# First layer's experts from resident weights with copies per tile, second layer's transposes moved

### What is the reference?

```python
x = _layernorm(x + _L0_attn_ref(x, ...))        # gated linear attention
x = _layernorm(x + _L0_xattn_ref(x, ctx_768, ...))
x = _layernorm(x + _L0_ffn_ref(x, Wg, W1, W2, W3))
x = _layernorm(x + _L1_attn_ref(x, ...))        # window of 128 to each side
x = _layernorm(x + _L1_xattn_ref(x, ctx_768, ...))
x = _layernorm(x + _L1_ffn_ref(x, gate_w, w1, b1, w2, b2))

# _L0_ffn_ref: the best 2 of 8 experts per token, H = 512
top_vals, top_idx = jax.lax.top_k(x @ Wg, 2)
weights = softmax(top_vals) put at top_idx
for e in range(8):
    u, v = x @ W1[e], x @ W2[e]                 # 256 -> 512
    out += ((u * sigmoid(u) * v) @ W3[e]) * weights[..., e]

# _L1_ffn_ref: the best 2 of 8, cap = 320 rows per expert; fuller experts give nothing
h = silu(buf @ w1[e] + b1[e]); y = h @ w2[e] + b2[e]
```

### Which lines change?

The first layer's weights are loaded once per expert, eight loads, in the order of first use, into eight blocks of the arena, four of them once the last cross attention's residual of one stream is done and four after the other's. For each tile ScalarE (W1 and W3) and VectorE (W2) read the block's number into a register and copy that third of the weights into one working set, from which TensorE multiplies; each third is overwritten once the tile before has been multiplied with it. VectorE also works out the order of first use and the table of blocks. ScalarE and VectorE wait for the last stores of the layer before the first copy. In the second layer the transposes for expert e + 1 go between the first and the second product of expert e.

```diff
-WBUFS = 3
+WORDS = 3072
+BLOCKS = (2, 3, 4, 0, 7, 8, 9, 5)
+EARLY_BLOCKS = 4
+WORK, ROWS = 6, 1
...
-        w0t, slots0, experts1 = [], [], []
-        for k in range(WBUFS):
-            w0t.append(type("Weights", (), place(arena, COMMON + 3072 * k, COMMON + REGION, [
-                ("all", (3072,)), ])))
-            w0t[k].w1, w0t[k].w2, w0t[k].w3 = (view(arena, COMMON + 3072 * k + o, d) for o, d in
-                                               ((0, (KC, FH)), (1024, (KC, FH)), (2048, (MC, D))))
+        slots0, experts1 = [], []
+        work = place(arena, WORDS * WORK, WORDS * (WORK + 1), [("w1", (KC, FH)), ("w2", (KC, FH)), ("w3", (MC, D))])
         x0t = [sb(f"x0t{k}", [P, D]) for k in range(XBUFS)]
-        y0t = [view(arena, 2 * COMMON + REGION + D * k, (D,)) for k in range(XBUFS)]
+        y0t = [view(arena, WORDS * 10 + D * k, (D,)) for k in range(XBUFS)]
...
-            def load_weights(j):
-                sp.wait_ge(S("table"), 2 if j >= SURE else 1)
-                e = sp.value_load(table_i[0:1, j:j + 1], min_val=0, max_val=E - 1)
-                sp.dma_start(w0t[j % WBUFS].all, dram["m0_w"][bass.ds(e, 1), :, :].rearrange("e p a -> (e p) a")
-                             ).then_inc(S(f"t_w{j % WBUFS}"), 16)
-
             sp.wait_ge(S("h_res0"), X0.at(PAIRS))
             sp.wait_ge(S("placed"), 1)
-            for j in range(WBUFS):
-                load_weights(j)
+            sp.wait_ge(S("table"), 1)
+            for k, blk in enumerate(BLOCKS):
+                if k == EARLY_BLOCKS:
+                    sp.wait_ge(S("h_res1"), X0.at(PAIRS))
+                e = sp.value_load(first_i[0:1, k:k + 1], min_val=0, max_val=E - 1)
+                sp.dma_start(arena[:, WORDS * blk:WORDS * (blk + 1)], dram["m0_w"][bass.ds(e, 1), :, :].rearrange("e p a -> (e p) a")
+                             ).then_inc(S(f"landed{k}"), 16)
             for p in range(2):
                 send(p, PAIRS - 1, 0)
-            later = [n for n, _ in attn_items("s1") + attn_items("x1")]
-            for j in range(TILES0 - 2):
-                if j + WBUFS < TILES0:
-                    sp.wait_ge(S("t_y"), j + 1)
-                    load_weights(j + WBUFS)
-                if later:
-                    load_weight(sp, later.pop(0), "c_weights")
+            sp.wait_ge(S("t_y"), 1)
+            for n, _ in attn_items("s1") + attn_items("x1"):
+                load_weight(sp, n, "c_weights")
...
+            def weights0(j, part, used, signal):
+
+                if j < E:
+                    act.wait_ge(S(f"landed{j}"), 16)
+                if j:
+                    act.wait_ge(S(used), j)
+                act.wait_ge(S("table"), 3 if j >= SURE else 2)
+                blk = act.value_load(block_i[0:1, j:j + 1], min_val=0, max_val=max(BLOCKS))
+                nc.scalar.activation(arena[:, WORDS * WORK + 1024 * part:WORDS * WORK + 1024 * (part + 1)],
+                                     arena[:, bass.ds(blk * WORDS + 1024 * part, 1024)], ACT.Copy).then_inc(S(signal), 1)
+
+            act.wait_ge(S("store"), B)
+            weights0(0, 0, "t_u", "t_c1")
+            weights0(0, 2, "t_y", "t_c3")
             for j in range(TILES0):
                 gate0(j)
+                if j + 1 < TILES0:
+                    weights0(j + 1, 0, "t_u", "t_c1")
                 if j:
                     outputs0(j - 1)
+                    weights0(j, 2, "t_y", "t_c3")
...
+            def uses():
+
+                here, cum, after, rest = (present[:, k, :] for k in range(4))
+                link(v.tensor_scalar(here, whole[:, 0:E], 0.0, None, ALU.is_gt))
+                link(v.tensor_tensor_scan(cum, ones[:, 0:E], here, 0.0, ALU.mult, ALU.add))
+                link(v.scalar_tensor_tensor(out=after, in0=expert_no[:, :], scalar=cum[:, E - 1:E], in1=cum, op0=ALU.add, op1=ALU.subtract))
+                link(v.scalar_tensor_tensor(out=rest, in0=cum, scalar=-1.0, in1=after, op0=ALU.add, op1=ALU.subtract))
+                link(v.tensor_tensor(rest, rest, here, ALU.mult))
+                link(v.tensor_tensor(after, after, rest, ALU.add))
+                link(v.tensor_tensor(turn_of[:, :, :], after.unsqueeze(1).broadcast_to([P, E, E]),
+                                     expert_no[:, :].unsqueeze(2).broadcast_to([P, E, E]), ALU.is_equal))
+                link(v.tensor_tensor(turn_e[:, :, :], turn_of[:, :, :], expert_no[:, :].unsqueeze(1).broadcast_to([P, E, E]), ALU.mult))
+                link(v.tensor_reduce(first_use[:, :], turn_e[:, :, :], axis=AX.X, op=ALU.add))
+                v.tensor_copy(first_i[:, :], first_use[:, :]).then_inc(S("table"), 1)
+
+            def places():
+
+                link(v.tensor_tensor(turn_e[:, :, :], turn_of[:, :, :], blocks[:, :].unsqueeze(2).broadcast_to([P, E, E]), ALU.mult))
+                link(v.tensor_reduce(block_of[:, :], turn_e[:, :, :].rearrange("p s e -> p e s"), axis=AX.X, op=ALU.add))
+                link(v.tensor_tensor(step[:, 0:E - 1], block_of[:, 1:E], block_of[:, 0:E - 1], ALU.subtract))
+
+            def block_table(first, last):
 
                 n = last - first
-                mine, row, own, no = table[:, 0, 0:n], table[:, 1, 0:n], owned[:, 0:n, :], tile_no[:, 0:n]
+                own = own_step[:, 0:n, :]
+                link(v.tensor_tensor(own, own, step[:, :].unsqueeze(1).broadcast_to([P, n, E]), ALU.mult))
+                link(v.tensor_reduce(block_no[:, 0:n], own, axis=AX.X, op=ALU.add))
+                v.tensor_scalar(block_i[:, first:last], block_no[:, 0:n], block_of[:, 0:1], None, ALU.add).then_inc(S("table"), 1)
...
+                uses()
+                owners(0, SURE, sure[:, 1:E + 1], None)
+
+            def blocks_early():
+
+                places()
+                block_table(0, SURE)
...
+            def weights0(j):
+
+                if j < E:
+                    dve.wait_ge(S(f"landed{j}"), 16)
+                if j:
+                    dve.wait_ge(S("t_v"), j)
+                blk = dve.value_load(block_i[0:1, j:j + 1], min_val=0, max_val=max(BLOCKS))
+                v.tensor_copy(arena[:, WORDS * WORK + 1024:WORDS * WORK + 2048], arena[:, bass.ds(blk * WORDS + 1024, 1024)]
+                              ).then_inc(S("t_c2"), 1)
+
+            for p in range(2):
+                dve.wait_ge(S(f"logits{p}"), PAIRS)
+            dve.wait_ge(S("store"), B)
             turned0(0)
+            weights0(0)
             for j in range(TILES0):
                 if j + 1 < TILES0:
                     turned0(j + 1)
                 hidden0(j)
+                if j + 1 < TILES0:
+                    weights0(j + 1)
...
+                pe.wait_ge(S("t_c3"), j + 1)
                 for m in range(MC):
-                    ins = mm(bank(1, 3)[:, 0:D], slots0[p].hT[:, m, :], w0t[j % WBUFS].w3[:, m, :], start=(m == 0), stop=(m == MC - 1))
+                    ins = mm(bank(1, 3)[:, 0:D], slots0[p].hT[:, m, :], work["w3"][:, m, :], start=(m == 0), stop=(m == MC - 1))
                 ins.then_inc(S("t_y"), 1)
 
             turn0(0)
             for j in range(TILES0):
-                p, w = j % 2, w0t[j % WBUFS]
-                pe.wait_ge(S(f"t_w{j % WBUFS}"), 16 * (j // WBUFS + 1))
+                p = j % 2
+                pe.wait_ge(S("t_c1"), j + 1)
                 pe.wait_ge(S("t_xT"), j + 1)
-                hidden0(j, w.w1, bank(p, 1), "t_u")
+                hidden0(j, work["w1"], bank(p, 1), "t_u")
                 if j + 1 < TILES0:
                     turn0(j + 1)
                 if j > 1:
                     pe.wait_ge(S("t_h"), j - 1)
-                hidden0(j, w.w2, bank(p, 2), "t_v")
+                pe.wait_ge(S("t_c2"), j + 1)
+                hidden0(j, work["w2"], bank(p, 2), "t_v")
...
                 b = experts1[e % XBUFS]
-                if e + 1 < E:
-                    turn1(e + 1)
                 pe.wait_ge(S(f"t_w{e % XBUFS}"), weights_at(e))
                 pe.wait_ge(S("e_xT"), e + 1)
                 if e:
@@ -1707,6 +1780,8 @@
                         ins = mm(ps[:, 2 + m, 0:CAP], b.w1[:, k, m * P:(m + 1) * P], xT1[:, k, CAP * e:CAP * (e + 1)],
                                  start=(k == 0), stop=(k == KC - 1))
                     ins.then_inc(S("e_u"), 1)
+                if e + 1 < E:
+                    turn1(e + 1)
                 pe.wait_ge(S("e_h"), KC * (e + 1))
```

More of the change, by code:

```diff
@@ L165, in first_layer @@
                           {"split": [("hots",), ("table",)], "tout": [("place",)], "onT": [("raw",)], "wo": [("turned",)],
-                           "res": [("index",)], "rstd": [("gather",)]} if last else {})
+                           "res": [("index",), ("blocks",)], "rstd": [("gather",)]} if last else {})
         if n + 1 < PAIRS:
@@ L240, in build_program @@
         row_up = sb("row_up", [P, 1])
+        expert_no = sb("expert_no", [P, E])
+        blocks = sb("blocks", [P, E])
         nobody = sb("nobody", [P, TILES0])
@@ L244, in build_program @@
```

(58 more changed lines are left out.)

### What does the profiler show before the change?

The page is one execution under the profiler, slowest core; times in us unless marked ns, Lnnn a source line. Parts: engine busy times, 40 slices in busy tenths (PEclk is TensorE's granted clock), DMA queues, the critical chain, the costliest instruction groups (busy, mean ns, idle before and its releaser), DMA issues.

```text
span 1230.6 us, 20125 instructions
## 1 busy us (share of the span) xinstructions
PE 996.6 (81%) x8596; PEld 747.1 (61%) x8596; DVE 579.0 (47%) x1328; ACT 356.5 (29%) x491; POOL 229.2 (19%) x234
## 2 busy tenths in 40 slices
PE   6889889889888888878875798988879888974860
PEld 3656656756767777777774565756556575643540
DVE  2544545546773421111113826565673668554217
ACT  2433444344241121111110153252405324231112
POOL 0310310300402323232221000101100010103542
PEclk9899989989987999999997998999999899995985
DMA  6016115015006877777662000200100010005425
GB/s 173 2 39 201 39 39 180 1 39 180 1 2 252 302 291 276 280 275 261 246 255 85 1 2 5 69 2 5 39 32 2 5 35 2 2 1 162 133 90 197
DMA packets 68266, 129.23 MB, mean 105 GB/s; under 512 B 12801, under 2 KB 57745, under 8 KB 63185
## 3 DMA queue, kind: packets, MB, share of 16 engines
q1 hardware_dynamic: 57856, 109.91, 26.3%
q0 software_dynamic: 5664, 15.47, 3.4%
q10 hardware_dynamic: 4656, 2.56, 0.8%
HBM read 94.50 MB, written 33.42 MB: 104 GB/s over the span
## 4 chain that ended last, share of the span: by engine, by line
PE 52%; DVE 22%; DMA 13%; ACT 7%; issue 3%; POOL 2%; SPq 1%; ACTq 0%; POOLq 0%; DVEq 0%
DMA sb_arena<-in_m_w 11%; PE ps L1641 7%; PE ps L1329 6%; DVE sb_arena L798 6%; PE ps L1457 5%; ACT sb_arena L597 5%; PE ps L1523 5%; PE ps L1432 4%; DVE sb_arena L802 3%; PE ps L1651 3%; PE ps L1576 3%; PE ps L1479 2%; PE ps L1715 2%; PE ps L1707 2%; DVE sb_arena L770 2%
## 5 line engine op out<-in xcount | busy, mean ns | idle before, releaser
L1641 PE MATMUL ps<-sb_arena 128*128 128x128 f32 x1248 | 159.7, 283 | 41.1 <-DMA sb_arena<-in_m_w 40.4
L1641 PEld LDWEIGHTS ps<-sb_arena 128*128 128x128 f32 x1248 | 149.5, 196 | 54.6 <-DMA sb_arena<-in_m_w 53.6
L1219 POOL TENSOR_TENSOR sb_arena<-sb_arena,sb_neghalf 128x2 f32<-128x2 f32 x40 | 30.5, 762 | 578.7 <-DVE sb_arena L764 578.7
L597 ACT ACTIVATE sb_arena<-ps 77x2048 f32<-77x2048 f32 (+1 forms) x64 | 118.1, 1874 | 49.6 <-PE ps L1414 36.8
L1329 PE MATMUL ps<-sb_arena,sb_wreg 128*128 128x256 f32 (+1 forms) x512 | 108.1, 364 | 4.6 <-issue 3.8
L1329 PEld LDWEIGHTS ps<-sb_arena,sb_wreg 128*128 128x128 f32 (+1 forms) x512 | 89.4, 196 | 19.8 <-issue 8.3
L1432 PE MATMUL ps<-sb_arena 32*77 32x256 f32 (+1 forms) x1024 | 84.0, 453 | 10.6 <-ACT sb_arena L597 7.8
L1117 DVE COPY sb_arena<-ps 128x256 f32<-128x256 f32 x39 | 16.5, 424 | 156.4 <-PE ps L1635 156.4
L1651 PE MATMUL ps<-sb_arena 128*128 128x256 f32 x312 | 73.9, 380 | 0.6 <-ACT sb_arena L693 0.6
L1278 POOL DMA_INDIRECT outs<-sb_arena,sb_idx x39 | 38.4, 985 | 192.6 <-ACT sb_arena L693 192.6
L798 DVE TENSOR_REDUCE sb_arena<-ps 128x8 f32<-128x2048 f32 x32 | 70.7, 2281 | 3.5 <-PE ps L1386 3.5
(11 more groups left out here) (230 smaller groups left out, 1721.0 us busy)
## 6 DMA issues: line engine op xcount, KB each, us to landing
sb_arena<-in_m_w SPq DMA_DIRECT2D x39, 1536.0 KB
sent<-sb_xres SPq DMA_DIRECT2D x32, 256.0 KB, 3.0
sb_arena<-outs SPq DMA_DIRECT2D x16, 512.0 KB, 5.6
outs<-sb_zeros SPq DMA_DIRECT2D x4, 1664.0 KB, 9.7
sent<-sb_zeros SPq DMA_DIRECT2D x2, 2560.0 KB, 13.7
sb_arena<-in_m_w SPq DMA_DIRECT2D x16, 256.0 KB
early<-sb_xres SPq DMA_DIRECT2D x12, 256.0 KB, 2.9
sb_arena<-in_xT SPq DMA_DIRECT2D x8, 256.0 KB, 3.4
```

The lines of the kernel that those rows point to most:

```text
L597: nc.scalar.activation(dst, src, ACT.Exp).then_inc(S(f"h_PT{p}"), 1)
L1219: g.tensor_tensor(b.rstd, b.var, neghalf[:, 0:NT], ALU.pow).then_inc(S(f"{n}_rstd{p}"), 1)
L1641: ins = mm(to[:, m * P:(m + 1) * P], w[:, k, m * P:(m + 1) * P], slots0[j % 2].xT[:, k, :], start=(k == 0), stop=(k == KC - 1))
```

### How long did it take before?

| | |
|---|---|
| median of 3 runs | 1237.05 us |
| the profiled execution | 1232.22 us, span 1230.6 us |
| PE / DVE / ACT / POOL busy | 81% / 47% / 29% / 19% of the span |
| granted TensorE clock, mean | 0.928 |
| moved by DMA | 129.23 MB, mean 105 GB/s |
| load of an expert's weights, first layer | 39 times, 1536 KB each |
| TensorE's tiles of the first layer's experts | about 381 to 653 us of the span |
| the second layer's experts | up to about 1191 us of the span |

### Faster or slower?

Change in run time: -3.3%.

The changed kernel takes 1188.95 us (median of 4 runs, 1184.33 to 1192.25); the kernel before, measured again beside it, 1233.2 us. The ratio is 0.9667, with a 95% interval of 0.9624 to 0.971: 44 us less (36 to 46 by the interval), where 34 were forecast (1203 after 1237).

A forecast was written before the change was run, and what follows sets the result against it. The prediction took TensorE's 40.4 us wait for the first layer's expert weights as the limit, with TensorE running back to back once it was removed. 40.4 - 9 gave 31 us; 1237 - 31 - 3 = 1203 us, between 1192 and 1220.

The forecast's parts named there:

- this wait: First layer's expert tiles: TensorE stood still 40.4 us for weights; eight loads instead of 39 remove it after eight tiles.
- The copies fit beneath TensorE: First layer's tiles: first third there after 2.3 us, needed after 3.75; second takes about 2.5, needed after 4.0.
- The fear that a read could cost 2.5 us: ScalarE's register reads in the tiles: 8.0 us per tile, kernel about 1277 us; slower by over 2% given 0.05.
- The 9 us taken back: First layer's tiles: three losses of 3 us each set against the 40.4 us, leaving a net 31 us.
- a later first tile: Before the first layer's tiles: longer tables on VectorE and waits for the stores delay the first tile, 3 us.
- the pace at which the eight loads land: First eight tiles of the first layer: the eight loads land at about these tiles' pace, costing 3 us.
- late routing on VectorE that holds up copies: First layer's tiles: late routing on VectorE holds up the copy in a few tiles, 3 us.
- The term that was mis-sized: First layer's tiles: TensorE's work for a tile takes 5.80 us, against 7.11 us for a 1.5 MB load.
- the transposes moved between an expert's two products: Second layer's experts: they cover the last Silu, 0.54 us, seven times, less one exposed copy: 3 us gained.

### Why was the prediction right, and which steps were off?

**The main cause.** The gain is that TensorE no longer waits for the first layer's expert weights: 40.4 us of waiting in 29 stops before, none after, and the tiles of these experts went from 271.9 to 229.5 us. The prediction named this wait, and its removal, and was right in both; its 1203 us for the kernel stand against 1188.95. It did not ask why the wait was there. The 39 loads were not too much for the queues. With three buffers, a load was issued only once the outputs of the tile three before were done; 0.7 us of SyncE and 7 us of DMA had then to pass before a product that TensorE was ready for after 5.5 us. With a fourth buffer, and the rows gathered eight tiles ahead, the kernel before does all its 39 loads, makes no copy, and takes 1185.49 us (ratio 0.9604, 0.9533 to 0.9675), as fast as the changed kernel's 1188.95 (0.9667, 0.9624 to 0.971). The queues moved 262 GB/s over the tiles before, and 323 in that kernel. The Trainium skill, in "DMA: Bandwidth & Descriptors", section "Bandwidth", gives 425 GB/s for a transfer of 16 MB issued from GpSimd on a core alone. The trace is near it for loads issued from SyncE, with 415 to 433 GB/s between 383 and 395 us, while the eight loads of the changed kernel run.

**What fewer bytes do buy.** With four weight buffers alone the weights came in time, but TensorE then waited 19.1 us for the gathered rows of its tiles, and the kernel took 1205.42 us. The small gathers, issued four tiles ahead, landed late while the queues moved 291 GB/s over the tiles. Eight loads avoid this, gathering further ahead does too. When 31 unused loads were put into the changed kernel, the wait for rows rose from 3.1 to 15.0 us and the tiles from 229.5 to 244.7, which shows the same from the other side.

**The copies fit beneath TensorE.** Each was predicted at up to 1.2 us (ScalarE) and 1.4 us (VectorE), with a register read of 0.3 to 0.5 us. They measured 1.06 us and 0.69 us, and the read 0.28 + 0.15 us on ScalarE. The fear that a read could cost 2.5 us and make the kernel slower was unfounded. TensorE waited for ScalarE's copies for 1.6 us ahead of the first tile, 0.9 us at one with late routing work, and 1.9 us at the last tile, 4.4 us in all. The last of these was for the copy of W3, for which the prediction had worked out no time.

**The 9 us taken back.** Three terms of 3 us each were put against the 40.4: a later first tile, the pace at which the eight loads land, and late routing on VectorE that holds up copies. Counted from TensorE's start on the last product of the cross attention's probabilities with its values, the tiles begin 24.25 us later before the change and 25.86 after it, so the first term was 1.6 us (all five traces without copies have 23.8 to 24.3, all three with them 25.8 to 25.9). Neither TensorE nor a copy waited for one of the eight loads to land; TensorE waited 3.1 us for the rows of two early tiles, whose gathers took 7.39 and 7.15 us beside the loads. The late routing cost 2.0 us of TensorE's time directly (0.6 before the change) and 0.9 through a copy, and the last tile's 1.9 us were not foreseen. TensorE's idle time in the tiles fell by 41.7 - 8.0 = 33.7 us; less the 1.6 it is 32, where 31 were predicted. The sum held, but in part by luck: two of its terms were of the right size with another wait in them, one was twice too large, and one was missing.

**The term that was mis-sized.** The prediction took 5.80 us as TensorE's own work for a tile, and the idle time as all that a wait costs. A tile takes 5.51 us when TensorE does not stop. The first product after a stop took 2.05 us and without one 1.78, so each stop cost 0.27 us beyond its idle time; 29 stops make an estimated 7.8 us, against the 8.7 us by which the recorded busy time fell. (The stops with a low clock behind them fall on both sides: the first product took 3.62 us after one before the change, at a granted clock of 0.66, and 3.10 after one in the changed kernel, at 0.70.) This is most of the 10 us by which the gain was undersized. Three lines of the timeline before show where the 0.27 us are (start, us, engine, line; a product of 16 matmuls that follows the transposes without a stop, and one behind a stop of 2.15 us):

```profile
546.81 0.38 PE L1635 MATMUL ps<-sb_ident,sb_x0t 128*128 128x128 f32 x2
547.03 1.95 PE L1641 MATMUL ps<-sb_arena 128*128 128x128 f32 x16
...
552.87 2.05 PE L1641 MATMUL ps<-sb_arena 128*128 128x128 f32 x16 [2.15 <-DMA sb_arena<-in_m_w]
```

Without a stop the product starts 546.81 + 0.38 - 547.03 = 0.16 us before the work ahead of it ends; behind a stop this overlap is lost, and the product itself is 0.10 us longer.

**The second layer.** For the transposes moved between an expert's two products, 3 us were predicted. The traces bear it out: the experts take 56.1 us in the old order (where no long stop falls among them) and 52.2 with the transposes moved (52.6 in the changed kernel). In the kernel's time it cannot be told from nothing: moving them alone gives a ratio of 0.9972 (0.9929 to 1.0015), and with them put back the changed kernel takes 1185.5 us. The two profiles, before and after, differ by 8.6 us here; some 5 of them are a stop of TensorE of 3.94 us, with a granted clock of 0.57 in the 3 us behind it, that came in one execution. It was in none of the four other traces with the same order of code. What caused it was not found.

### What carries over to other kernels?

A wait for a load has two readings, too many bytes or too late an issue, and the trace says which is the likelier before a line is written: compare the GB/s over the stage (262 here) with what the same queues reach elsewhere in the trace (339 here in the 5 us from 602 us on), and the load's time with the work between its trigger and its use (0.7 + 7.1 us against 5.5). That settles where to look; here the run with earlier loads and gathers showed it. Here one more buffer, with the small gathers issued earlier as well, was worth as much as holding all weights on the chip and copying them three times per tile. The Trainium skill, in "Perfetto Trace Analysis", section "Roofline", says that where matmul and HBM utilization are both low the kernel is bound by latency and dependencies. The tiles before were bound in that way too, with busy shares that were not low: 85% for TensorE and 73% for the DMA engines.

When one wait is removed by pulling a stream ahead, look for the next stream that shares its queues. And a difference between two profiles in a stage that the edit barely touches has to be seen in a third before it is counted.

### What did the runs show that was not expected?

One load of 1.5 MB took 6.9 to 7.5 us in the stretch looked at with no other weight load in flight (loads added to the changed kernel, one at a time), which is 1.57 MB / 7.2 us = 218 GB/s, while eight issued together ran at 415 GB/s and over. Issuing loads sooner raised the rate here as well as hiding the time: in the kernel with four buffers and rows gathered eight ahead a load took 11.23 us and yet the stage had 323 GB/s.

Two executions of the same instructions reached the first layer's expert tiles at 381.5 us (the kernel before) and 389.6 us (the kernel with only the second layer's part). Their windows up to 380 us (columns: window, length, busy time of PE, PEld, DVE, ACT and POOL, granted clock, DMA share, GB/s), first before, then the other:

```profile
0.00:380.00 380.00, 324.45 (x2542) 235.49 (x2542) 196.78 (x467) 144.89 (x211) 67.03 (x64) 0.93 0.26 81
```

```profile
0.00:380.00 380.00, 328.95 (x2518) 236.30 (x2518) 194.60 (x456) 142.40 (x206) 60.91 (x57) 0.91 0.23 73
```

The second has the lower granted clock and is 8 us behind. That is within the spread among the runs of the kernel before, 1224.09 to 1240.88 us. So stages were compared here from their own first instruction, and small differences by the ratios alone.
